# A two-layer convolution and expert kernel: full-height edge matmuls with ScalarE's normalisation, and one table number per tile with no GpSimd preparations

## What was changed

ScalarE, not VectorE, normalises the groups 1 to 7 of the first convolution; VectorE, not GpSimd, makes their low parts. The edge matmuls on low parts contract 128 rows, not 64 (the tile's other half is zero), and stand in a run of three behind the three on high parts. All main weights are rounded ahead of the edge weights. In layer 0, expert and place of a tile stand in one number, which SyncE takes apart; the second half's tail fills are issued in the steps 2 to 16 of the tile loop. The second convolution's sign weights are loaded by SyncE and made by one Sign on ScalarE; only the border of the image tiles is zeroed, by VectorE in the tile loop.

```diff
-    eL = [sb(f"edge_lo{i}", [P // 2, NB, TP], F32R) for i in range(2)]
+    eL = [sb(f"edge_lo{i}", [P, NB, TP], F32R) for i in range(2)]
-    HI_ORDER = [x for a in range(NS) for x in (*(p for p in PAIRS if p[0] == a), a)]
+    HI_ORDER = [*PAIRS, *range(NS)]
...
             def look_up(n):
                 last = min(n + 4, NT0)
-                return (values(tab[0:1, 0, n:last], E - 1), values(tab[0:1, 1, n:last], (2 * HROWS - N) // TPB))
+                both = values(tab[0:1, n:last], (2 * HROWS - N) // TPB * E + E - 1)
+                return [v % E for v in both], [v // E for v in both]
...
             for s in range(NT0 + 2):
-                if s == 0:
-                    fill_tails(1)
...
                 if s >= 2:
                     store_y(s - 2)
+                if s in range(2, 2 + 2 * E, 2):
+                    fill_tails(1, s // 2 - 1, s // 2)
+                if s == 2 * E + 2:
+                    sp.dma_start(kraw[:], k1w.rearrange("i j c o -> c (i j) o")).then_inc(k_in, 16)
...
# GpSimd
-            for g in range(1, NG):
-                pool.wait_ge(xH_ok, g + 1)
-                if g > 1:
-                    pool.wait_ge(xL_ok, g)
-                nc.gpsimd.tensor_tensor(xL[:, g, :, 1:TP - 1], xn1[:], part(xH[:, g, :, 1:TP - 1]),
-                                        ALU.subtract).then_inc(xL_ok, 1)
-                if g > 1:
-                    split(g - 2)
-            split(E - 2)
-            split(E - 1)
+            for k in range(E):
+                split(k)
...
-            pool.wait_ge(gate_ok, NB)
-            pool.dma_start(kraw[:], k1w.rearrange("i j c o -> c (i j) o")).then_inc(k_in, 16)
-            pool.wait_ge(ext_out, 32)
-            pool.wait_ge(posy_ok, 2)
-            for t in (*pH, *pL):
-                nc.gpsimd.memset(part(t[:]), 0.0).then_inc(pad_ok, 1)
-            pool.wait_ge(k_in, 16)
-            nc.gpsimd.tensor_scalar(kneg[:], kraw[:], 0.0, None, ALU.is_lt).then_inc(k_pn, 1)
-            pool.wait_ge(k_pn, 1)
-            nc.gpsimd.tensor_scalar(kraw[:], kraw[:], 0.0, None, ALU.is_gt).then_inc(k_pn, 1)
-            pool.wait_ge(k_pn, 2)
-            nc.gpsimd.tensor_tensor(kS[:], kraw[:], kneg[:], ALU.subtract).then_inc(k_ok, 1)
# ScalarE
-            for g in range(1, 3):
-                tiles_hi(g)
-            for g in range(3, NG + 3):
+            def norm1(g):
+                act.wait_ge(shift1, g)
+                act.wait_ge(xL_ok, g)
+                for t in range(NB):
+                    i = nc.scalar.activation(xn1[:, t, :], X[:, g, t, :], ACT.Identity,
+                                             bias=lnb3[g % 2][:, 8, t:t + 1], scale=lnb3[g % 2][:, 7, t:t + 1])
+                i.then_inc(xn1_ok, 1)
+                act.wait_ge(xn1_ok, g + 1)
+                nc.scalar.activation(xH[:, g, :, 1:TP - 1], xn1[:], ACT.Copy).then_inc(xH_ok, 1)
+
+            for g in range(1, NG + 3):
                 if g < NG:
-                    tiles_hi(g)
+                    std(var1, g + 1, 0, std1, lnb3[g % 2])
                 o = g - 3
-                for h in range(2):
+                for h in range(2 if o >= 0 else 0):
                     act.wait_ge(conv_done, 2 * o + h + 1)
                     nc.scalar.activation(y0[:, o, TPB * h:TPB * (h + 1), :], conv_bank(o, h), ACT.Identity,
                                          bias=convb[:, o:o + 1]).then_inc(y0_ok, 1)
+                if g < NG:
+                    norm1(g)
...
+                if isinstance(n, int) and n == NT0 - 8:
+                    act.wait_ge(k_in, 16)
+                    nc.scalar.activation(kS[:].rearrange("p k c -> p (k c)"), kraw[:].rearrange("p k c -> p (k c)"),
+                                         ACT.Sign).then_inc(k_ok, 1)
# VectorE
-            with dve.Fori(1, 3) as g:
-                norm1(g)
-            dve.wait_ge(x_in[2], 16 * NS * (NG - 3))
-            norm1(3)
-            constants()
-            with dve.Fori(4, NG) as g:
-                norm1(g)
-                conv_stats(g - 4)
+            def low_1(g):
+                dve.wait_ge(xH_ok, g + 1)
+                tt(xL[:, g, :, 1:TP - 1], xn1[:], part(xH[:, g, :, 1:TP - 1]), ALU.subtract).then_inc(xL_ok, 1)
+
+            for g in range(1, NG):
+                if g == 3:
+                    dve.wait_ge(x_in[2], 16 * NS * (NG - 3))
+                var_1(g)
+                if g > 1:
+                    low_1(g - 1)
+                shift_1(g)
+                if g == 3:
+                    constants()
+                if g >= 4:
+                    conv_stats(g - 4)
+            low_1(NG - 1)
...
+                if isinstance(n, int) and n in (4, 5):
+                    dve.wait_ge(ext_out, 32)
+                    for t in (pH if n == 4 else pL):
+                        nc.vector.memset(part(t[:, ::NW + 1, :]), 0.0)
+                        nc.vector.memset(part(t[:, 1:NW + 1, ::NH + 1]), 0.0).then_inc(pad_ok, 1)
# TensorE
                     for j in range(KW):
-
                         mm(conv_bank(g, h), weS[:, g, j, :], eS[g % 2][:, b, j:j + C], start=False, stop=False)
-                        i = mm(conv_bank(g, h), weS[0:P // 2, g, j, :], eL[g % 2][:, b, j:j + C], start=False,
+                    for j in range(KW):
+                        i = mm(conv_bank(g, h), weS[:, g, j, :], eL[g % 2][:, b, j:j + C], start=False,
                                stop=j == KW - 1)
```

More of the change, by code:

```diff
@@ L185, in build @@
     posy = sb("y_rows_of_tokens", [P, 2, 2, HALF, NG], U32)
-    tab = sb("tile_table", [P, 2, NT0], I32)
+    tab = sb("tile_table", [P, NT0], I32)
     ends = sb("expert_ends_int", [P, 2, E], I32)
@@ L218, in build @@
     end_3 = at[0]
-    at[0] = base_k = (nc.sbuf_usable_end - 3 * 4 * KW * KW * C) // 32 * 32
+    at[0] = base_k = (nc.sbuf_usable_end - 2 * 4 * KW * KW * C) // 32 * 32
     assert end_3 <= base_k
     kraw = sb("conv1_w_raw", [P, KW * KW, C])
-    kneg = sb("conv1_w_neg", [P, KW * KW, C])
     end_d = at[0]
@@ L289, in build @@
         "bias_transposed", "bias_ok", "conv_w_hi_ok", "conv_w_lo_ok", "conv_edge_w_lo_ok")
-    ln1_ch, var1, std1, xn1_ok, xH_ok, xL_ok = sems("ln1_chain", "var1", "std1", "xn1_ok", "x_hi_ok", "x_lo_ok")
+    ln1_ch, var1, std1, shift1, xn1_ok, xH_ok, xL_ok = sems(
+        "ln1_chain", "var1", "std1", "shift1", "xn1_ok", "x_hi_ok", "x_lo_ok")
     edge_in = sems("edge_in_even", "edge_in_odd")
@@ L314, in build @@
     back_in = sems("rows0_back_even", "rows0_back_odd")
-    k_in, k_pn, k_ok, pad_ok = sems("conv1_w_in", "conv1_w_signs", "conv1_w_ok", "image_border_ok")
+    k_in, k_ok, pad_ok = sems("conv1_w_in", "conv1_w_ok", "image_border_ok")
     ln3_ch, var3, std3, shift3, xn3_ok, tr3_ok, pH_ok, pL_ok = sems(
@@ L520, in store_y, with fill_tails @@
                 sp.dma_start(ys4[n], yz[:, n % 2, :]).then_inc(ys_out[n % 2], 16)
-            def fill_tails(h):
+            def fill_tails(h, first=0, last=E):
                 sp.wait_ge(tab_ok, h + 1)
-                for end in values(ends[0:1, h, :], 2 * HROWS - N):
+                for end in values(ends[0:1, h, first:last], 2 * HROWS - N):
                     sp.dma_start(xs[ds(end, N), :].rearrange("(p t) r -> p t r", t=TPB),
@@ L1131, in _, with var_1, shift_1 @@
             dve.wait_ge(x_in[1], 16 * NS * 2)
-            with dve.Fori(1, 3) as g:
-                norm1(g)
-            dve.wait_ge(x_in[2], 16 * NS * (NG - 3))
-            norm1(3)
-            constants()
-            with dve.Fori(4, NG) as g:
-                norm1(g)
-                conv_stats(g - 4)
+            def var_1(g):
+                if g >= 3:
+                    dve.wait_ge(xn1_ok, g - 1)
+                c1.turn(g)
+                norm_var(c1, lambda t: X[:, g, t, :], var1, lnb3[g % 2])
+            def shift_1(g):
+                small = lnb3[g % 2]
+                norm_rstd(c1, std1, g + 1, small)
+                stt(small[:, 8, :], small[:, 5, :], -1.0, small[:, 7, :], ALU.mult, ALU.mult).then_inc(shift1, 1)
+            def low_1(g):
[13 more added lines that the diff above has]
+            low_1(NG - 1)
             with dve.Fori(NG - 4, NG) as g:
@@ L1233, in table @@
                 cr(stt(tacc[:, 1], ftile[:], float(N // TPB), tacc[:, 1], ALU.mult, ALU.add))
-                cr(ts(tab[:, 0, h * TH:(h + 1) * TH], tacc[:, 0], float(E - 1), None, ALU.min))
+                cr(ts(tacc[:, 0], tacc[:, 0], float(E - 1), float(h * HROWS // TPB * E), ALU.min, ALU.add))
                 cr(nc.vector.tensor_copy(ends[:, h, :], count0[:]))
-                ts(tab[:, 1, h * TH:(h + 1) * TH], tacc[:, 1], float(h * HROWS // TPB), None, ALU.add).then_inc(tab_ok, 1)
+                stt(tab[:, h * TH:(h + 1) * TH], tacc[:, 1], float(E), tacc[:, 0], ALU.mult, ALU.add).then_inc(tab_ok, 1)
                 cr(nc.vector.tensor_copy(count0[:], desc[:, 3, :]))
```

## What the kernel has to compute

```python
x = x + L0_conv(_ln_c(x), ...)             # 3x3 over (channel, row), batch norm, leaky ReLU; x is 8x32x32x128
t = _to_tokens(x)                          # 8192 tokens of 128
t = t + L0_ffn(_ln_t(t), ...)              # top-2 of 8 experts, 128 -> 256 -> 128, GELU
x = _from_tokens(t, x)
x = x + lax.conv(_ln_c(x), sign(w))        # 3x3, 128 -> 128 channels, NHWC
t = _to_tokens(x)
t = t + L1_ffn(_ln_t(t), ...)              # top-1 of 8 experts, 128 -> 512 -> 128, ReLU, capacity 1280
```

## Where the time went without the edit

| | |
|---|---|
| median time | 816.02 us (813.74 to 818.64) |
| profiled execution, its own time | 818.55 us |
| profiled execution, span | 816.4 us |
| TensorE busy | 589.9 us, 72% |
| VectorE busy | 582.7 us, 71% |
| ScalarE busy | 501.6 us, 61% |
| GpSimd busy | 518.0 us, 63% |
| granted TensorE clock, 37 to 105 us | 0.90 |
| edge matmuls, line 1587 and line 1588 | 36 and 36 recorded in the stretch 36 to 110 us, mean 497 and 519 ns |
| second eight fills, issued by SyncE | from 241.46 us, 7.19 us |
| eight normalising activations, line 900 | 3.18 us |
| ScalarE's wait for hidden, line 869 | 1.67 us and 0.59 us before the two from 337.54 us |
| GpSimd's sign work, lines 700, 702, 704 | 3.16, 3.13 and 2.71 us, 324.41 to 333.58 us |
| VectorE hidden_lo, line 1312, on the chain of waits | 3.12 us from 331.01 us |

### Profiler output for the unedited kernel

How to read it: one execution, slowest core, us unless ns; L and a number is a source line. 1 busy time by engine, 2 the same in 40 slices (tenths; PEclk the granted TensorE clock), 3 DMA queues, 4 the chain that set the end, 5 groups by cost and what they waited for, 6 DMA issues and landing times.

```text
span 816.4 us, 12357 instructions
## 1 busy us (share of the span) xinstructions
PE 589.9 (72%) x2809; PEld 455.9 (56%) x2809; DVE 582.7 (71%) x1739; ACT 501.6 (61%) x874; POOL 518.0 (63%) x519
## 2 busy tenths in 40 slices
PE   0189994543437998899996888875920899999970
PEld 0155654443336776687865677754720677777750
DVE  3698516899975676777795699948750488889890
ACT  7722215765545897698987486646540677777750
POOL 5444310577777777337777777677774077777784
PEclk9988996555558999999998898896865999999985
DMA  9956679975339989689894465456754224555410
GB/s 200 207 119 157 161 191 296 306 190 162 134 120 282 309 312 332 217 276 332 298 335 143 126 212 165 143 177 202 234 164 122 74 87 133 148 145 149 135 36 10
DMA packets 122582, 153.90 MB, mean 189 GB/s; under 512 B 16341, under 2 KB 90300, under 8 KB 121377
## 3 DMA queue, kind: packets, MB, share of 16 engines
q1 hardware_dynamic: 108352, 124.85, 52.9%
q0 software_dynamic: 13984, 28.46, 10.9%
q10 hardware_dynamic: 192, 0.02, 0.0%
HBM read 80.42 MB, written 70.42 MB: 185 GB/s over the span
## 4 chain that ended last, share of the span: by engine, by line
PE 31%; DVE 20%; issue 15%; POOL 14%; SPq 9%; DMA 6%; ACT 3%; POOLq 1%; DVEq 0%; ACTq 0%
POOL rows_back L714 9%; PE banks L1553 8%; PE banks L1554 7%; PE banks L1555 7%; POOL slots_scratch L730 5%; PE banks L1559 4%; SPq L424 4%; PE banks L1588 3%; PE banks L1587 2%; DMA tile_rows<-l_rows_scratch 2%; DMA tile_w<-l_weights_scratch 2%; DVE ln_stats L1083 2%; DVE l_z_neg L1506 2%; DVE l_hidden_lo L1490 2%; SPq L500 2%
## 5 line engine op out<-in xcount | busy, mean ns | idle before, releaser
L714 POOL DMA_INDIRECT rows_back<-l_y_scratch,y_rows_of_tokens x128 | 138.0, 1078 | 68.4 <-issue 43.0
L688 POOL DMA_INDIRECT l_rows_scratch<-rows,slots x128 | 129.3, 1010 | 68.8 <-issue 68.8
L762 POOL DMA_INDIRECT out_x<-l_out,rows_rest x80 | 86.7, 1083 | 26.8 <-issue 26.8
L869 ACT ACTIVATE hidden<-banks,tile_w 128x512 f32<-128x512 f32 x92 | 63.3, 688 | 25.6 <-PE banks L1555 17.0
L730 POOL DMA_INDIRECT slots_scratch<-rows_out,slot x64 | 64.1, 1002 | 19.5 <-issue 18.6
L1696 PE MATMUL banks<-image_hi,conv_w_sign 128*128 128x512 f32 x144 | 68.6, 476 | 1.5 <-DVE image_lo L1380 1.5
L1289 DVE TENSOR_TENSOR tile_x_lo<-banks,tile_x_hi 128x512 fp32r<-128x512 f32 x46 | 31.8, 691 | 51.9 <-ACT tile_x_hi L860 51.7
L1696 PE MATMUL banks<-image_lo,conv_w_sign 128*128 128x512 f32 x144 | 66.7, 463 | 0.0
L1312 DVE TENSOR_TENSOR hidden_lo<-hidden,hidden_hi 128x512 fp32r<-128x512 f32 x92 | 64.7, 744 | 0.0
L1490 DVE TENSOR_TENSOR l_hidden_lo<-l_hidden,l_hidden_hi 128x512 fp32r<-128x512 f32 (+1 forms) x96 | 59.8, 623 | 5.5 <-ACT l_hidden_hi L1007 5.4
L1025 ACT ACTIVATE l_hidden<-banks,l_biases 128x512 f32<-128x512 f32 (+1 forms) x96 | 59.7, 621 | 5.0 <-PE banks L1555 4.2
(11 more groups left out here) (271 smaller groups left out, 1852.8 us busy)
## 6 DMA issues: line engine op xcount, KB each, us to landing
tile_w<-l_weights_scratch SPq DMA_DIRECT2D x46, 518.0 KB, 5.1
tile_rows<-l_rows_scratch SPq DMA_DIRECT2D x46, 272.0 KB, 3.9
l_y_scratch<-y_rows SPq DMA_DIRECT2D x46, 256.0 KB
slots_scratch<-empty_row SPq DMA_DIRECT2D x8, 1290.0 KB, 16.9
l_weights_scratch<-l_w_split SPq DMA_DIRECT2D x16, 512.0 KB, 4.3
l_w_parts<-l_weights_scratch SPq DMA_DIRECT2D x8, 1024.0 KB, 7.2
rows_norm<-slots_scratch SPq DMA_DIRECT2D x8, 640.0 KB, 4.5
conv_w_raw<-in_L_conv_weight SPq DMA_DIRECT2D x4, 1152.0 KB, 16.7
```

The lines of the kernel that those rows point to most:

```text
L688: nc.gpsimd.indirect_dma_start(out=xs, out_offset=bass.IndirectOffsetOnAxis(ap=pos[:, k, b, g:g + 1], axis=0), in_=rowb[:, b, g, :], in_of ...
L714: nc.gpsimd.indirect_dma_start(out=back[:, b % HALF, k, g, :], out_offset=None, in_=ys[0:(h + 1) * TH * N, :], in_offset=bass.IndirectOffs ...
L762: nc.gpsimd.indirect_dma_start(out=out_rows, out_offset=bass.IndirectOffsetOnAxis(ap=rB[q][:, k0 + t, C + 1:C + 2].bitcast(U32), axis=0), ...
L869: nc.scalar.activation(hb[:, 2 * q + f, :], ps[:, 2 * q + f, :], ACT.Gelu, bias=part(W[r][:, 2 * F0 + f:2 * F0 + f + 1])).then_inc(gelu_ok, 1)
```

## On the chip

Change in run time: -3.1%.

| | before | changed |
|---|---|---|
| median time | 815.22 us (813.74 to 818.64, 4 runs) | 790.68 us (787.11 to 792.95, 4 runs) |
| ratio | | 0.9689, 95% interval 0.9638 to 0.974 |
| profiled execution, span | 816.4 us | 791.1 us |
| last eviction of the first convolution starts | 124.2 us | 110.2 us |
| first tile's high part, ScalarE | 237.6 us | 223.6 us |

The kernel became 24.5 us faster. The two profiled executions, 818.55 and 792.95 us, are both longer than their medians. Read downwards, the table says where they differ: 14.0 us are gained by the end of the convolution, the routing only carries them, the first half of layer 0's tiles adds 11.9 us (25.9 at the gathers), and nothing behind it moves by more than 1.5 us against that. From the first gather to the last GpSimd's transfers take 180.1 us before and 181.6 us in the changed kernel.

What follows compares the result with a forecast made beforehand. TensorE was taken to bound the convolution, ScalarE layer 0's tiles, and GpSimd's gathers the chain behind. Terms 14 + 4 + 5 + 1.5 - 2 gave 22.5 us, so 793.5 us, between 781 and 804.

Steps and rivals of the forecast that it cites:

- Spacing, 96 times 0.19 us: First convolution: 96 edge matmuls start 0.24 us apart instead of 0.43, worth 18 us, of which 13 to 15 stay.
- the part given back: First convolution: edge copies wait for a longer chain with ScalarE's normalisation, reducing 18 us to 13 to 15.
- The 7.8 us a group: First convolution: estimated time of a column group after the change, where it was 9.4 us.
- GpSimd's sign work stalls VectorE: Layer 0's tiles, near 335 us: ScalarE's waits beside GpSimd's sign operations and a stretched VectorE subtraction go, 5 us gained.
- Fills ahead of the fourth tile: Start of layer 0's tiles: moving eight fills into the loop removes most of ScalarE's 4.75 us wait, 4 us gained.
- Look-ups: Layer 0's tiles: shorter look-ups gain 1 to 2 us, entered in the sum as 1.5 us.
- Sign and small memsets: Layer 0's tiles: the Sign on ScalarE and the small memsets cost 2 us, taken off the gain.
- The path behind: From GpSimd's gathers at 358.93 us, on the chain until 540 us: an earlier store moves everything behind it.

## Review

### Why the prediction was right, and where it wasn't

**The main cause.** The kernel became 24.5 us faster, and the largest part comes from the first convolution's edge matmuls. Before, each pair alternated between 128 and 64 contracted rows, and each started 0.43 us after the last; with all of them on 128 rows they start 0.24 us apart. That edit alone took the kernel from 812.98 to 802.85 us, and all of the convolution's part to 797.46 us; the layer-0 part is the rest, 7 to 9 us. What costs is the change of height, not the height and not the order: with the low matmuls on 64 rows but in runs of three, 0.19 us was lost once a run, at the change of height, and a run on 64 rows was as fast as one on 128. The clock isn't the reason either: with the old edge matmuls they were 0.43 us apart also where the granted clock was 1.00. The page "TensorEngine Tiling (Array Packing)" of the Trainium skill, Key Properties, says that changing the tiling mode drains TensorE; the trace agrees in that each change costs time, 0.19 us.

**Spacing, 96 times 0.19 us, 18 us less 3 to 5 given back: right, with a reason half wrong.** The prediction had 14 us for the convolution, 13 to 15; the medians give 15.5 us for this part, with 13 to 20 us by the interval. That the last eviction started just 14.0 us earlier is partly luck. In the profile of before the granted clock was 0.84 to 0.86 between 60 and 90 us, and the kernel with only the normalisation moved, whose edge matmuls are the same and whose clock was 1.00 there, was done 6.0 us sooner; the changed kernel's profile lost up to 3 us in the same way, and three others with the same convolution were done at 107.2, 108.1 and 108.9 us and not at 110.2. The forecast also mixes two ways of counting: 9.4 less 7.8 us a group is 12.8 us for 8 groups, below its own 13 to 15.

TensorE's waits for edge copies rose from 1.4 to 7.1 us, which is the part given back, and a little more than forecast. The prediction blamed ScalarE's new normalisation for it. It isn't to blame: with only the edge matmuls changed and VectorE still normalising, those waits were 5.8 us, and 4.4 us more for GpSimd's low parts. Moving the normalisation helped, 802.85 to 797.46 us, but only behind faster matmuls; alone it gave 815.51 us against 815.72. The 7.8 us a group held: from 61.82 to 100.29 us the edges of six groups started 7.7 us apart on average, between 7.2 and 8.5. The 9.4 us before held only where the clock was 1.00; earlier groups were 10.9 us apart.

**GpSimd's sign work stalls VectorE: right, 5 us forecast.** Put back, it cost 5.6 us by medians (796.32 against 790.68 us) and 8.0 us by the ratios to before. The cleanest measure is the one tile's step that it falls into, 8.7 us where it is 3.8 otherwise, 4.9 us. Two VectorE subtractions took 6.01 us in place of 1.29 while it ran, and GpSimd had 17.43 us to spare, so the work was free for its own engine and dear for another. The page "SBUF — State Buffer" of the Trainium skill, Who interferes with whom, has a VectorE instruction with two SBUF inputs contend with a GpSimd instruction that reads SBUF; the trace agrees: one subtraction took 2.97 us and ended 0.3 us behind a GpSimd operation with one input, the other took 3.12 us and ended 0.55 us behind one with two. A VectorE product with one input in PSUM kept its 0.68 us beside a GpSimd operation.

**Fills ahead of the fourth tile, 4 us forecast: mis-sized.** The term was read from the 4.75 us that ScalarE waited for the fourth tile, and took the fills in the loop as free. At the front it was right: with the eight fills put back there, the fifth tile came 4.6 to 6.3 us later than in three kernels that have them in the loop. By the twentieth tile only 2.1 to 3.7 us of that were left, because the kernels with fills in the loop lost some of it between; 1.6 to 2.7 us were left at the gathers and 1.3 us (2.6 by ratios) in the time, neither clear of chance. So a wait at the start is worth less than its length when the work that caused it is moved and not removed.

**Look-ups 1.5 us, Sign and small memsets -2 us forecast: the second was mis-sized.** From the twenty-fifth tile to the last, where the Sign falls (1.17 us on ScalarE at 380.58 us), it is 82.2 to 82.3 us with it and 82.1 us with the sign work on GpSimd: 0.2 us at most. The rest is what is left over: the stretch from the first tile to the gathers is 119.7 us on average of four profiles with the old tiles' code and 109.95 on average of two with the new, 9.8 us less; 4.9 of it are the sign work and about 2 the fills, which leaves about 3 us for look-ups, memsets and the image's preparations, with 1.5 us of chance either way. No run has these alone.

**The path behind: right.** The prediction said that GpSimd's gathers run on without pause, so that what the tiles gain by the middle of layer 0 moves everything. GpSimd waited for no other engine and no transfer between its first and its last gather, before or in the changed kernel, and the two started 180 to 182 us apart in all eight kernels that were run. The first gather moved by 25.9 us, the last by 24.4, the last scatter to layer 1 by 24.9 and the end by 25.3 us. The last tile moved by 26.7 us; the chain that the profile follows back runs over the tiles up to that point, in both kernels. Which of the two paths binds the other the runs don't separate, as they moved together.

The sum was 22.5 us and 793.5 us; measured, 24.5 us and 790.68 us. The sign work came out at its term. The fills were forecast about 2 us too high, and the convolution about 1.5 us and the rest of the tiles' work about 3 us too low. So the small miss of 2 us is larger misses that partly cancel.

### What to carry to other kernels

In a stream of matmuls compare starts, not durations, and where the contracted height alternates, pad the short operand with zeros: here the full rows cost no time, and the changes of height did. Work put on an idle engine is free only if it doesn't hold up another one; look at the durations of its neighbours while it runs. An idle time read from a trace is not the gain. If the work behind it is only moved, it costs something at its new place, so follow the difference from step to step and not only at the first.

### What the runs showed of the hardware

The granted clock made the same instructions last differently from one execution to the next: between 52 and 60 us it was 0.62 in the changed kernel and 1.00 in the one with the same convolution and the old tiles, with 23 and 34 matmuls done, and their convolutions ended 3 us apart. In the first of them TensorE had waited 2.58 us for edge copies, and matmuls were 0.43 us apart from 51.87 to 58 us, where they were 0.24 us apart otherwise. It had done so before: matmuls started 0.24 us apart up to 39 us, TensorE then waited 3.79 us, and from 44.6 us they were 0.43 us apart, for 3 us. That is the lower of its two levels, 1.2 and not 2.4 GHz. Not every fall stood right behind a wait: in the kernel before, TensorE waited for nothing after 51.5 us, and its clock was 0.50 from 56 to 60 us. At that lower clock the edge matmuls that alternate in height started 0.72 us apart and those of one height 0.43 us, so a change of height cost 0.29 us there and 0.19 us at the higher one. A difference of 3 us between two single profiles of this kernel says nothing without that column.
